# Projection stage of a four-layer graph network: one landing bank for each product, a new order of the products, and the first keys ahead of the last norm

## The chip, the cores and the metric

The kernel runs on one core of a Trainium2 chip. The metric is the device time of one launch, in microseconds (us); a kernel's time is the median of its runs. Five engines work side by side, each on its own queue of instructions, and wait for each other through semaphores: TensorE (PE in the profile, its weight loads PEld), VectorE (DVE), ScalarE (ACT), GpSimd (POOL) and SyncE (SP), which here only issues transfers.

## What the kernel computes

A node table of 4096 x 128 goes through four graph layers over one dense 4096 x 4096 adjacency matrix, each followed by a residual sum and a layer norm:

```
x = layernorm(x + relu((D^-1 A' x) W0.T + b0))          # layer 0
x = layernorm(x + relu(A (x W1) + b1))                  # layer 1
x = layernorm(x + diffusion(x) + sig(alpha) * (softmax(beta * cos_sim * A) x - x))   # layer 2
q, k, v, r = x Wq + bq, x Wk + bk, x Wv + bv, x Ws + bs # projections of layer 3
out = softmax(q k.T / sqrt(32), masked where A == 0) v  # 4 heads of 32
beta = sigmoid(concat(out, r, out - r) Wb)
x = layernorm(x + beta * r + (1 - beta) * out)
```

The change concerns the line with the projections and its seam with layer 2.

## The kernel before

The four layers run one after the other; the program is written out without loops on the chip. Layer 2 works on 16 blocks of 256 rows (`HC = 16`, `HW = 256`). In it PE, ACT and DVE are staggered over `body2(jj, b)`, a step of eight units: scores of block `jj`, turning and mixing of block `jj - 1` and, five units into the step, the last sums of block `jj - 2`, which two transposes (`nat2`) put back into natural row order. DVE then forms the residual and its mean and variance (a chain counted by the semaphore `fin2`, seven steps a block), POOL takes the root (`rstd_pool[2]`), and DVE writes the normed rows to `xb` (`x3_done`). The mixing sums alternate between the PSUM tensors `sums` and `turned[2]`; the last block, 15, has `turned[2]`.

The projection stage works on 8 products of 512 rows (`NC = 8`, `CW = 512`). PSUM has eight banks of 128 x 512: `pair[0]` and `pair[1]` (two each), `turned[0..2]` and `sums`. For product `j`:

- `turn_x3(j)` (PE, L732) transposes four 128 x 128 blocks of `xb` into `sums`; `x3t_out` (ACT, L992) copies them to `x3t[j % 2]`.
- `project_k` (PE, L739) multiplies `wk` into `turned[1]`. ACT (L1004) adds the bias and writes the high part of the keys, `k_out[:, 0]`; DVE (`low`, L1450) writes what that rounding left over, `k_out[:, 1]`.
- `project` (PE): `rows` (L747) makes values (`wv`) into `turned[0]` and skip rows (`ws`) into `turned[2]`, in natural row order, eight matmul instructions each. Then it turns the input of product `j + 1`. Then the queries (`wq`, L758) go to `turned[0]`, as soon as DVE (`plus`, L1444) has moved the values to `xa`. Then the spreads (L768): for each of the four heads two matmuls that place the head's keys, high and low part, into a bank of `pair`.
- ACT adds the bias of the queries (L1009) and copies the keys of heads 0 and 1 to `keys` (L1012); DVE takes the low part of the queries (L1450), and the keys of heads 2 and 3 (L1460).
- SP saves the skip rows (L530) and the queries (L533) to DRAM, loads a further quarter of adjacency rows for POOL's masks (L514) and the queries of the first attention block (L509).

An fp32 matmul counts as two instructions of the trace, so `wk` with 512 columns has two rows, and four blocks of `wv` have eight. PE signals each finished result through `pp_mm` (eight a product, `PPM`), ACT and DVE each taken one through `pp_act` and `pp_dve` (`PPA = 4`, `PPD = 6`). An engine's waits on these counters set the order among engines; on its own engine every instruction runs in the order written.

At the seam PE puts `turn_x3(0)` and `project_k(0)` into the last step of layer 2, ahead of the last block's two transposes. DVE finishes the whole norm of block 15 and waits for `x3_done` before it starts product 0. POOL takes the last root, makes the eight masks of the first attention block (L1146, from rows that SP loads), and goes on. After product 7 PE waits until ACT and DVE have taken everything, and attention begins with the first scores (L786).

Of the kernel before, what the change touches and what calls it, by code (L numbers as in the profile page):

```python
# [26 lines left out]
P = 128  # L27
# [66 lines left out]
def graph_layers(nc, a):  # L94
    ctx = ExitStack()
    with ctx:
# [13 lines left out]
        mix_sums = [sums, turned[2]]  # L110
        banks = [pair[0][:, 0:CW], pair[0][:, CW:QW], pair[1][:, 0:CW], pair[1][:, CW:QW]]
# [305 lines left out]
        def _(sp):  # L417
# [148 lines left out]
        def _(pe):  # L566
# [120 lines left out]
            def body2(jj, b):  # L687
                for u in range(UNITS):
# [51 lines left out]

            def project(j):
                c = j % 2

                def rows(o, w, taken):
                    wait(pe, pp_dve, PPD * (j - 1) + taken)
                    for i in range(CT):
                        mm = pe.matmul(o[:, i * P:(i + 1) * P], x3t[c][:, i * P:(i + 1) * P], w[:, :],  # L747
                                       start=True, stop=True)
                    mm.then_inc(pp_mm, 1)

                rows(turned[0], wv, 4)
# [10 lines left out]
                for h in range(HEADS):  # L762
                    if h < 2:
                        wait(pe, pp_act, PPA * (j - 1) + 3 + h)
                    else:
                        wait(pe, pp_dve, PPD * (j - 1) + 3 + h)
                    for w in range(2):
                        mm = pe.matmul(banks[h], spread[:, h, w, :], k_out[c][:, w, :], start=(w == 0), stop=(w == 1))  # L768
                    mm.then_inc(pp_mm, 1)

            lagged(pe, HC, 2, body2)

            for j in range(NC):
                if j > 0:
                    project_k(j)
# [112 lines left out]
        def _(act):  # L888
# [111 lines left out]
            def project(j):  # L1000
# [630 lines left out]
```

## Time and profile before

| | |
|---|---|
| median of 3 runs (lowest to highest) | 2044.4 us (2043.44 to 2045.3) |
| the profiled execution: its time, its span | 2045.29 us, 2043.5 us |
| busy share of the span | PE 97%, DVE 86%, ACT 65%, POOL 34% |
| mean granted clock of TensorE | 0.991 of full speed |
| layers 0 and 1, layer 2, projections, attention | to about 443, to 977, to 1034, to 2043 us |

Times of events are us from the start of the span. A row of a timeline gives start, duration, engine, line, operation, output and inputs, how many instructions it merges, and in brackets how long the engine had been idle and who released it. A row of the chain gives only the time by which the link moved the end on, so a matmul's link is shorter than its own duration, and its end is start plus that time.

### The profile page before, as it was taken

Reading aid. Unit: us, or ns where it says so; the run is one execution under the profiler, and the core shown is the slowest. Engines: PE = TensorE matmul, PEld = TensorE weight load, DVE = VectorE, ACT = ScalarE, POOL = GpSimd, SP = SyncE. Lnnn points to the kernel's source line nnn. Section 1 sums busy time; section 2 is a strip of 40 time slices with the busy share of each in tenths; the row PEclk is TensorE's granted clock in tenths of the full one; section 3 lists DMA queues with packets and bytes.
Section 4 is the critical chain, followed back from the end, with each engine's and each line's share of the span. In section 5 each row is a group of like instructions: output and inputs, shape, how many; then the busy total and the mean of one; then the engine's idle time right before and its main releaser. Section 6 shows DMA issues by size and latency. Waiting matters only on the chain.

```text
span 2043.5 us, 37443 instructions
## 1 busy us (share of the span) xinstructions
PE 1990.2 (97%) x14080; PEld 1513.2 (74%) x14080; DVE 1749.6 (86%) x3583; ACT 1334.1 (65%) x1643; POOL 698.6 (34%) x384
## 2 busy tenths in 40 slices
PE   8999989988999999999999999999999999999997
PEld 3444577867888888888767777777777777777775
DVE  5998889976888888887688999999999999999996
ACT  0000168755454544443379999999999999999996
POOL 1331242330000000000463455555555464545421
PEclk9999999998999999999999999999999999999999
DMA  9888889957777777776542222232322332322300
GB/s 365 317 298 298 303 314 344 357 220 278 260 266 271 276 263 260 261 269 198 168 145 72 90 79 71 97 99 64 101 69 78 99 90 73 93 76 79 98 13 6
DMA packets 104737, 366.69 MB, mean 179 GB/s; under 512 B 9201, under 2 KB 31217, under 8 KB 100465
## 3 DMA queue, kind: packets, MB, share of 16 engines
q1 hardware_dynamic: 103792, 362.20, 51.2%
q8 instruction: 115, 1.88, 0.4%
q0 software_dynamic: 768, 2.10, 0.3%
q14 instruction: 62, 0.50, 0.1%
HBM read 353.78 MB, written 10.49 MB: 178 GB/s over the span
## 4 chain that ended last, share of the span: by engine, by line
PE 87%; DVE 7%; POOL 3%; ACT 2%; issue 1%; DMA 0%; SPq 0%; ACTq 0%; DVEq 0%; POOLq 0%
PE turned L803 23%; PE pair L786 12%; PE sums L820 12%; PE pair L611 10%; PE turned L674 5%; PE turned L683 5%; PE sums L683 5%; DVE low L1256 3%; PE pair L576 3%; PE pair L578 3%; PE pair L577 3%; PE sums L829 1%; POOL rstd L1091 1%; POOL var_e L1089 1%; PE pair L768 1%
## 5 line engine op out<-in xcount | busy, mean ns | idle before, releaser
L803 PE MATMUL turned<-ident,score 128*128 128x128 f32 x4096 | 525.8, 275 | 0.7 <-ACT probt L1033 0.4
L1024 ACT ACTIVATE score<-score,negmax 128x2048 f32<-128x2048 f32 x256 | 512.7, 2005 | 16.0 <-DVE negmax L1496 7.2
L803 PEld LDWEIGHTS turned<-ident,score 128*128 128x128 f32 x4096 | 464.7, 142 | 73.5 <-issue 36.5
L1033 ACT COPY probt<-turned 128x512 f32<-128x512 f32 x704 | 372.2, 593 | 75.5 <-PE turned L803 71.0
L1483 DVE CUSTOM_DVE_ANT_0 score<-pair,mask 128x1024 f32<-128x1024 f32 x256 | 306.7, 1218 | 30.1 <-PE pair L786 29.1
L1483 DVE CUSTOM_DVE_ANT_0 score<-pair,xb 128x1024 f32<-128x1024 f32 x256 | 306.9, 1218 | 29.1 <-PE pair L786 29.1
L786 PE MATMUL pair<-keys,qs 128*128 128x512 f32 x1024 | 326.2, 426 | 4.1 <-DVE qmax L1483 3.1
L1089 POOL TENSOR_SCALAR var_e<-mv 128x2 f32<-128x2 f32 (+1 forms) x48 | 40.2, 837 | 810.8 <-DVE mv L1425 461.5
L1146 POOL TENSOR_SCALAR mask<-rows 128x1024 bf16<-128x1024 f32 x64 | 232.5, 3633 | 92.9 <-DMA rows<-in_adj_rows 89.3
L1146 POOL TENSOR_SCALAR xb<-rows 128x1024 bf16<-128x1024 f32 x64 | 232.5, 3632 | 72.7 <-DMA rows<-in_adj_rows 69.2
L1380 DVE SCALAR_TENSOR_TENSOR mix<-cols,dis,turned 128x256 f32<-128x256 f32 x512 | 222.1, 476 | 37.8 <-PE turned L674 36.0
L820 PE MATMUL sums<-probt,xa 128*32 128x256 f32 x4096 | 247.8, 382 | 0.2 <-DVE probt L1491 0.2
L611 PE MATMUL pair<-raw,xa 128*128 128x512 f32 x512 | 224.4, 599 | 8.4 <-DMA raw<-in_adj_cols 8.4
L1491 DVE COPY probt<-turned 128x512 f32<-128x512 f32 x320 | 207.7, 682 | 23.9 <-PE turned L803 20.1
L786 PEld LDWEIGHTS pair<-keys,qs 128*128 128x128 f32 x1024 | 166.0, 190 | 59.6 <-issue 26.9
L1222 DVE CUSTOM_DVE_ANT_0 prob<-pair,rows,scal 128x1024 f32<-128x1024 f32 x128 | 163.9, 1282 | 53.0 <-PE pair L578 53.0
L820 PEld LDWEIGHTS sums<-probt,xa 128*32 128x32 f32 x4096 | 119.5, 109 | 100.4 <-DVE att L1538 22.3
L611 PEld LDWEIGHTS pair<-raw,xa 128*128 128x128 f32 x512 | 97.7, 192 | 128.7 <-issue 120.3
L972 ACT ACTIVATE prob<-prob,negmax 128x4096 f32<-128x4096 f32 x32 | 118.9, 3715 | 111.5 <-DVE negmax L1226 111.5
L976 ACT ACTIVATE prob<-prob,nrm 128x4096 f32<-128x4096 f32 x32 | 118.9, 3715 | 66.1 <-DVE nrm L1393 66.1
L674 PE MATMUL turned<-ident,prob 128*128 128x128 f32 x1024 | 154.5, 274 | 2.1 <-ACT prob L976 1.6
L674 PEld LDWEIGHTS turned<-ident,prob 128*128 128x128 f32 x1024 | 127.5, 141 | 36.8 <-ACT prob L976 2.7
(138 smaller groups left out, 2734.8 us busy)
## 6 DMA issues: line engine op xcount, KB each, us to landing
raw<-in_adj_cols SPq DMA_DIRECT2D x128, 1024.0 KB, 5.0
rows<-in_adj_rows SPq DMA_DIRECT2D x32, 2048.0 KB, 7.6
cols<-in_adj_cols SPq DMA_DIRECT2D x128, 512.0 KB, 4.7
rows<-in_adj_rows SPq DMA_DIRECT2D x128, 512.0 KB, 4.3
qs<-q_dram SPq DMA_DIRECT2D x128, 64.0 KB
q_dram<-q_out SPq DMA_DIRECT2D x8, 512.0 KB, 3.6
rest_in<-rest_dram SPq DMA_DIRECT2D x16, 256.0 KB, 6.1
xa<-in_x SPq DMA_DIRECT2D x4, 512.0 KB, 10.8
```

Of the source, the lines that this page charges most:

```text
L611: mm = pe.matmul(o, xa[:, d], raw[:, slot(g), :, m, :], start=(t == 0), stop=(t == NT - 1))
L674: mm = pe.transpose(turned[slot][:, m * HW + i * P:m * HW + (i + 1) * P], prob[b][i][:, t * P:(t + 1) * P], ident[:, :])
L683: mm = pe.matmul(mix_sums[b][:, 0:HW], xa[:, t * D:(t + 1) * D], mix[(2 * v + s) % 4][:, m, :], start=(t == 0), stop=(t == NT - 1))
L786: mm = pe.matmul(pair[k % 2][:, half_ * CW:(half_ + 1) * CW], qs[h][:, i * P:(i + 1) * P], keys[h][:, m], start=True, stop=True)
L803: mm = pe.transpose(turned[slot][:, m * P:(m + 1) * P], score[s % 2][:, t * P:(t + 1) * P], ident[:, :])
L820: mm = pe.matmul(sums[C * m:C * m + C, 0:HW], xa[:, t * D + C * h:t * D + C * h + C], probt[:, t, :], start=(q == 0), stop=(q == QUADS - 1))
L1024: act.activation(score[s % 2][:, m], score[s % 2][:, m], ACT.Exp, bias=negmax3[:, s % 2:s % 2 + 1], accum_out=den3[:, h, half_, i:i + 1]). ...
L1033: act.copy(probt[:, 4 * q:4 * q + 4, i * P:(i + 1) * P], turned[bank_no[STEPS * jj + s, q] % 3][:, :].rearrange("p (m n) -> p m n", m=4))\
L1146: pool.tensor_scalar(masks[b][i][:, k * QW:(k + 1) * QW], rows3[k % 2][:, :], 0.0, MASKED, ALU.is_equal, ALU.mult).then_inc(mask_done, 1)
L1380: ins = dve.scalar_tensor_tensor(mix[(2 * v + s) % 4][:, m, :], cols2[v % 4][:, 2 * s + m, :], dis[:, t:t + 1], turned[slot][:, m * HW:(m ...
L1483: dve.tensor_tensor_reduce(score[s % 2][:, m], pair[k % 2][:, :], masks[b][i][:, m], float(C) ** -0.5, -3.0e38, ALU.add, ALU.max, qmax3[:, ...
L1491: dve.tensor_copy(probt[:, 4 * q:4 * q + 4, i * P:(i + 1) * P], turned[bank_no[STEPS * jj + s, q] % 3][:, :].rearrange("p (m n) -> p m n", ...
```

## The change

Every result of a product lands in a bank that no other result of the same product needs at that time, and the order on PE becomes keys, values, queries, turning, spreads, skip rows:

| result | bank before | bank after |
|---|---|---|
| turned input | `sums` | `pair[0]`, first half |
| keys | `turned[1]` | `turned[1]` |
| values | `turned[0]` | `sums` |
| queries | `turned[0]` | `turned[0]` |
| spread heads 0, 1, 2, 3 | four halves of `pair` | `turned[1]`, `pair[0]` second half, `pair[1]` first, second half |
| skip rows | `turned[2]` | `turned[2]` |

`project_kv` makes keys and values, the former also for product 0 within layer 2's last step. On DVE the norm of block 15 is taken out of that step: `finish2(15)` (residual, mean, variance) follows the keys' low part and the values of product 0, `normed2(15)` follows its last head copy. SP saves queries first and skip rows second. The diff, without the two functions that only hold moved lines (`finish2`, `normed2`) and without the old body of DVE's `project`:

```diff
@@ -108,6 +108,7 @@
         turned = [ps(f"turned{k}", [P, CW]) for k in range(3)]
         sums = ps("sums", [P, CW])
         mix_sums = [sums, turned[2]]
+        spread_to = [turned[1][:, :], pair[0][:, CW:QW], pair[1][:, 0:CW], pair[1][:, CW:QW]]
         banks = [pair[0][:, 0:CW], pair[0][:, CW:QW], pair[1][:, 0:CW], pair[1][:, CW:QW]]
 
 
@@ -527,11 +528,11 @@
             for j in range(NC):
                 b = j % 2
                 sp.wait_ge(pp_dve, PPD * j + 3)
+                sp.dma_start(q_dram[:, :, CW * j:CW * j + CW].rearrange("w p n -> p w n"),
+                             q_out[b][:, :, :].bitcast(F32)).then_inc(q_saved[b], 16)
+                sp.wait_ge(pp_dve, PPD * j + 6)
                 sp.dma_start(rest_dram[0, 2 * j:2 * j + 2, :, :].rearrange("c p n -> p c n"),
                              skip_out[b][:, :].rearrange("p (c n) -> p c n", c=2)).then_inc(skip_saved[b], 16)
-                sp.wait_ge(pp_dve, PPD * j + 4)
-                sp.dma_start(q_dram[:, :, CW * j:CW * j + CW].rearrange("w p n -> p w n"),
-                             q_out[b][:, :, :].bitcast(F32)).then_inc(q_saved[b], 16)
                 if j + 2 < HT * NQ:
                     sp.wait_ge(mask_done, j + 1)
                     load_rows3(0, j + 2)
@@ -713,10 +714,10 @@
                     if before:
                         mix_product(r - 1, (v - 1) % UNITS, 1, (parity + (v == 0)) % 2)
                     if (jj, u) == (HC + 1, 2):
-                        pe.wait_ge(fin2, FIN2 * (HC - 1))
                         turn_x3(0)
                     if (jj, u) == (HC + 1, 4):
-                        project_k(0)
+                        pe.wait_ge(fin2, FIN2 * (HC - 1))
+                        project_kv(0)
                     if u == 5 and inside(jj - 2, HC):
                         pe.wait_ge(agg2_out, jj - 1)
                         for i2 in range(HT):
@@ -727,52 +728,59 @@
             pe.wait_ge(hi_done, NC)
             def turn_x3(j):
                 pe.wait_ge(x3_done, HC // NC * (j + 1))
+                if j == 0:
+                    pe.wait_ge(sc2_out, UNITS * HC)
                 wait(pe, x3t_done, j)
                 for i in range(CT):
-                    mm = pe.transpose(sums[:, i * P:(i + 1) * P], xb[:, CW * j + i * P:CW * j + (i + 1) * P], ident[:, :])
+                    mm = pe.transpose(banks[0][:, i * P:(i + 1) * P], xb[:, CW * j + i * P:CW * j + (i + 1) * P], ident[:, :])
                 mm.then_inc(x3_turn, 1)
 
-            def project_k(j):
+            def columns(j, o, w):
+                pe.matmul(o[:, :], w[:, :], x3t[j % 2][:, :], start=True, stop=True).then_inc(pp_mm, 1)
+
+            def rows(j, o, w):
+                for i in range(CT):
+                    mm = pe.matmul(o[:, i * P:(i + 1) * P], x3t[j % 2][:, i * P:(i + 1) * P], w[:, :],
+                                   start=True, stop=True)
+                mm.then_inc(pp_mm, 1)
+
+            def project_kv(j):
                 pe.wait_ge(x3t_done, j + 1)
                 if j > 0:
-                    pe.wait_ge(pp_dve, PPD * (j - 1) + 1)
-                pe.matmul(turned[1][:, :], wk[:, :], x3t[j % 2][:, :], start=True, stop=True).then_inc(pp_mm, 1)
+                    pe.wait_ge(pp_act, PPA * (j - 1) + 3)
+                columns(j, turned[1], wk)
+                if j > 0:
+                    pe.wait_ge(pp_dve, PPD * (j - 1) + 2)
+                rows(j, sums, wv)
 
             def project(j):
-                c = j % 2
-
-                def rows(o, w, taken):
-                    wait(pe, pp_dve, PPD * (j - 1) + taken)
-                    for i in range(CT):
-                        mm = pe.matmul(o[:, i * P:(i + 1) * P], x3t[c][:, i * P:(i + 1) * P], w[:, :],
-                                       start=True, stop=True)
-                    mm.then_inc(pp_mm, 1)
-
-                rows(turned[0], wv, 4)
-                if j == 0:
-                    pe.wait_ge(fin2, FIN2 * HC)
-                rows(turned[2], ws, 3)
+                if j > 0:
+                    pe.wait_ge(pp_dve, PPD * (j - 1) + 3)
+                columns(j, turned[0], wq)
                 if j + 1 < NC:
                     turn_x3(j + 1)
-                pe.wait_ge(pp_dve, PPD * j + 2)
-                pe.matmul(turned[0][:, :], wq[:, :], x3t[c][:, :], start=True, stop=True).then_inc(pp_mm, 1)
                 if j == 0:
                     pe.wait_ge(spread_done, 1)
                 pe.wait_ge(pp_dve, PPD * j + 1)
                 for h in range(HEADS):
-                    if h < 2:
-                        wait(pe, pp_act, PPA * (j - 1) + 3 + h)
-                    else:
-                        wait(pe, pp_dve, PPD * (j - 1) + 3 + h)
+                    if j > 0 and h == 1:
+                        pe.wait_ge(pp_act, PPA * (j - 1) + 4)
+                    if j > 0 and h > 1:
+                        pe.wait_ge(pp_dve, PPD * (j - 1) + 2 + h)
                     for w in range(2):
-                        mm = pe.matmul(banks[h], spread[:, h, w, :], k_out[c][:, w, :], start=(w == 0), stop=(w == 1))
+                        mm = pe.matmul(spread_to[h], spread[:, h, w, :], k_out[j % 2][:, w, :], start=(w == 0), stop=(w == 1))
                     mm.then_inc(pp_mm, 1)
+                if j == 0:
+                    pe.wait_ge(fin2, FIN2 * HC)
+                else:
+                    pe.wait_ge(pp_dve, PPD * (j - 1) + 6)
+                rows(j, turned[2], ws)
 
             lagged(pe, HC, 2, body2)
 
             for j in range(NC):
                 if j > 0:
-                    project_k(j)
+                    project_kv(j)
                 project(j)
 
 
@@ -988,8 +996,8 @@
 
             def x3t_out(j):
                 act.wait_ge(x3_turn, j + 1)
-                wait(act, pp_mm, PPM * (j - 2) + 4)
-                act.copy(x3t[j % 2][:, :], sums[:, :]).then_inc(x3t_done, 1)
+                wait(act, pp_mm, PPM * (j - 1))
+                act.copy(x3t[j % 2][:, :], banks[0]).then_inc(x3t_done, 1)
 
             lagged(act, HC, 1, body2)
             act.wait_ge(spread_in, 16)
@@ -1002,14 +1010,14 @@
                 wait(act, pp_mm, PPM * (j - 1))
                 act.wait_ge(pp_mm, PPM * j + 1)
                 act.activation(k_out[c][:, 0, :], turned[1][:, :], ACT.Identity, bias=bk[:, :]).then_inc(pp_act, 1)
+                wait(act, q_saved[c], 8 * (j - c))
+                act.wait_ge(pp_mm, PPM * j + 3)
+                act.activation(q_out[c][:, 0, :], turned[0][:, :], ACT.Identity, bias=bq[:, :]).then_inc(pp_act, 1)
                 if j + 1 < NC:
                     x3t_out(j + 1)
-                wait(act, q_saved[c], 8 * (j - c))
-                act.wait_ge(pp_mm, PPM * j + 4)
-                act.activation(q_out[c][:, 0, :], turned[0][:, :], ACT.Identity, bias=bq[:, :]).then_inc(pp_act, 1)
                 for h in range(2):
-                    act.wait_ge(pp_mm, PPM * j + 5 + h)
-                    act.copy(keys[h][:, CW * j:CW * j + CW], banks[h]).then_inc(pp_act, 1)
+                    act.wait_ge(pp_mm, PPM * j + 4 + h)
+                    act.copy(keys[h][:, CW * j:CW * j + CW], spread_to[h]).then_inc(pp_act, 1)
 
             for j in range(NC):
                 project(j)
@@ DVE, layer 2 @@
+            def finish2(c):
...
+            def normed2(c):
...
             def body2(jj, b):
...
+                    if u == 6 and 2 <= jj <= HC:
+                        finish2(jj - 2)
+                    if u == 7 and 2 <= jj <= HC:
+                        normed2(jj - 2)
 
             lagged(dve, HC, 2, body2)
 
 
-            dve.wait_ge(x3_done, HC)
...
+            def plus(j, n, o, bias, dst):
+                dve.wait_ge(pp_mm, PPM * j + n)
+                dve.tensor_tensor(dst.rearrange("p (i d) -> p i d", d=D), o[:, :].rearrange("p (i d) -> p i d", d=D),
+                                  bias[:, :].rearrange("p (o d) -> p o d", o=1).broadcast_to([P, CT, D]), ALU.add)\
+                    .then_inc(pp_dve, 1)
+
+            def low_part(j, n, o, bias, dst):
+                dve.wait_ge(pp_act, PPA * j + n)
+                dve.scalar_tensor_tensor(dst[:, 1, :], o[:, :], bias[:, :], dst[:, 0, :].bitcast(F32),
+                                         ALU.add, ALU.subtract).then_inc(pp_dve, 1)
+
+            for j in range(NC):
+                b = j % 2
+                low_part(j, 1, turned[1], bk, k_out[b])
+                plus(j, 2, sums, bias_v, xa[:, CW * j:CW * j + CW])
+                if j == 0:
+                    finish2(HC - 1)
+                low_part(j, 2, turned[0], bq, q_out[b])
+                for h in range(2, HEADS):
+                    dve.wait_ge(pp_mm, PPM * j + 4 + h)
+                    dve.tensor_copy(keys[h][:, CW * j:CW * j + CW], spread_to[h]).then_inc(pp_dve, 1)
+                if j == 0:
+                    normed2(HC - 1)
                 wait(dve, skip_saved[b], 8 * (j - b))
+                plus(j, 8, turned[2], bias_s, skip_out[b][:, :])
```

## Rows read from the trace of the kernel before

**Rows 1.** Busy by stretch: us, PE, PEld, DVE, ACT, POOL, PEclk, DMA share, GB/s.

```profile
983.90:986.20 2.30, 0.01 (x1) 0.01 (x1) 2.26 (x5) 0.56 (x1) 2.30 (x1) 1.00 0.17 57
986.20:988.00 1.80, 1.80 (x4) 0.95 (x5) 0.53 (x1) 0.20 (x1) 1.72 (x2) 0.65 0.21 68
988.00:990.40 2.40, 2.40 (x8) 1.89 (x7) 0.81 (x2) 1.66 (x3) 2.40 (x1) 0.55 0.29 97
1002.40:1008.45 6.05, 6.05 (x34) 4.51 (x33) 3.91 (x7) 2.94 (x6) 3.23 (x2) 1.00 0.74 237
```

**Rows 2.** The chain that ended last (start, us), products 0, 1, 2 and 7.

```profile
979.14 0.86 PE turned L739 x2
...
986.19 1.57 PE turned L758 x2
987.76 3.01 PE pair L768 x8
990.77 0.86 PE turned L739 x2
...
1002.80 0.86 PE turned L739 x2
1003.66 1.78 PE turned L747 x16
1005.44 0.44 PE sums L732 x4
...
1005.88 1.12 PE turned L758 x2
1007.01 1.83 PE pair L768 x8
...
1026.95 0.87 PE turned L739 x2
```

**Rows 3.** Timeline of product 2: start, us, engine, line, operation, [idle before].

```profile
1002.64 1.02 PE L739 MATMUL turned<-x3t,wk 128*128 128x512 f32 x2
...
1003.75 0.69 ACT L1004 ACTIVATE k_out<-turned,bk 128x512 fp32r<-128x512 f32 x1 [1.03 <-PE turned L739]
...
1004.48 0.75 DVE L1450 SCALAR_TENSOR_TENSOR k_out<-turned,bk,k_out 128x512 fp32r<-128x512 f32 x1 [0.74 <-ACT k_out L1004]
1005.14 0.68 DVE L1444 TENSOR_TENSOR xa<-turned,bias_v 128x512 f32<-128x512 f32 x1
...
1005.91 0.59 ACT L992 COPY x3t<-sums 128x512 f32<-128x512 f32 x1 [1.47 <-PE sums L732]
...
1007.10 0.69 ACT L1009 ACTIVATE q_out<-turned,bq 128x512 fp32r<-128x512 f32 x1 [0.60 <-PE turned L758]
1007.69 1.06 ACT L1012 CAST keys<-pair 128x512 fp32r<-128x512 f32 x2
...
1008.49 1.28 DVE L1460 CAST keys<-pair 128x512 fp32r<-128x512 f32 x2
...
1009.01 0.47 SPq L514 DMA_DIRECT2D rows<-in_adj_rows  x1
```

**Rows 4.** Timeline of product 0: DVE's norm and POOL's first masks.

```profile
980.26 0.61 DVE L1416 TENSOR_SCALAR lin<-turned,dis 128x128 f32<-128x128 f32 x2 [3.24 <-PE turned L723]
...
981.94 0.25 DVE L1425 BATCH_NORM_AGGREGATE mv<-stats 128x2 f32<-128x6 f32 x2
...
983.38 7.36 POOL L1146 TENSOR_SCALAR mask<-rows 128x1024 bf16<-128x1024 f32 x2
```

**Rows 5.** Timeline of DVE alone, two short stretches at 983.5 and 984.5.

```profile
983.40 1.09 DVE L1431 TENSOR_SCALAR xb<-res,mv,rstd 128x128 f32<-128x128 f32 x1 [1.21 <-POOL rstd L1091]
...
984.42 0.33 DVE L1431 TENSOR_SCALAR xb<-res,mv,rstd 128x128 f32<-128x128 f32 x1
```

**Rows 6.** Timeline of the stage's end: last mask, first attention matmuls.

```profile
1026.64 3.63 POOL L1146 TENSOR_SCALAR mask<-rows 128x1024 bf16<-128x1024 f32 x1 [2.31 <-DMA rows<-in_adj_rows]
...
1034.03 1.17 PE L786 MATMUL pair<-keys,qs 128*128 128x512 f32 x4 [1.01 <-issue]
```

More of the change, by code:

```diff
@@ L1393, in norm2 @@
                 dve.tensor_tensor(nrm2[:, 2, i:i + 1], nrm2[:, 1, i:i + 1], sig2, ALU.mult).then_inc(nrm_chain, 1)
+            def finish2(c):
+                o = mix_sums[c % 2]
+                fin.round(c)
+                dve.wait_ge(nat2, c + 1)
+                for i2 in range(HT):
+                    fin.add(dve.tensor_scalar(lin2[:, i2 * P:(i2 + 1) * P], o[:, i2 * P:(i2 + 1) * P],
+                                              dis[:, HT * c + i2:HT * c + i2 + 1], None, ALU.mult))
+                fin.sync()
+                fin.link(dve.scalar_tensor_tensor(res2[:, :], xa[:, HW * c:HW * c + HW], negsig2, lin2[:, :], ALU.mult, ALU.add))
+                for i2 in range(HT):
+                    fin.add(dve.bn_stats(stats[:, i2, :], res2[:, i2 * P:(i2 + 1) * P]))
+                fin.sync()
+                for i2 in range(HT):
+                    fin.add(dve.bn_aggr(mv[:, i2, :], stats[:, i2, :]))
+                fin.done()
+            def normed2(c):
+                dve.wait_ge(fin2, FIN2 * (c + 1))
+                dve.wait_ge(rstd_pool[2], 2 * (c + 1))
+                for i2 in range(HT):
+                    ins = dve.tensor_scalar(xb[:, HW * c + i2 * P:HW * c + (i2 + 1) * P], res2[:, i2 * P:(i2 + 1) * P],
+                                            mv[:, i2, 0:1], rstd[:, i2:i2 + 1], ALU.subtract, ALU.mult)
+                ins.then_inc(x3_done, 1)
             def body2(jj, b):
@@ L1411, in body2 @@
                         mix_tiles(r + 1, 1, v, 1, c)
-                    if u == 6 and inside(jj - 2, HC):
-                        fin.round(jj - 2)
-                        dve.wait_ge(nat2, jj - 1)
-                        for i2 in range(HT):
-                            fin.add(dve.tensor_scalar(lin2[:, i2 * P:(i2 + 1) * P], mix_sums[b][:, i2 * P:(i2 + 1) * P],
-                                                      dis[:, bass.ds(HT * (jj - 2) + i2, 1)], None, ALU.mult))
-                        fin.sync()
-                        fin.link(dve.scalar_tensor_tensor(res2[:, :], xa[:, bass.ds(HW * (jj - 2), HW)], negsig2,
-                                                          lin2[:, :], ALU.mult, ALU.add))
-                        for i2 in range(HT):
-                            fin.add(dve.bn_stats(stats[:, i2, :], res2[:, i2 * P:(i2 + 1) * P]))
-                        fin.sync()
-                        for i2 in range(HT):
-                            fin.add(dve.bn_aggr(mv[:, i2, :], stats[:, i2, :]))
-                        fin.done()
@@ L1427, in body2 @@
-                    if u == 7 and inside(jj - 2, HC):
-                        dve.wait_ge(fin2, FIN2 * (jj - 1))
-                        dve.wait_ge(rstd_pool[2], 2 * (jj - 1))
-                        for i2 in range(HT):
-                            ins = dve.tensor_scalar(xb[:, bass.ds(HW * (jj - 2) + i2 * P, P)],
-                                                    res2[:, i2 * P:(i2 + 1) * P], mv[:, i2, 0:1], rstd[:, i2:i2 + 1],
-                                                    ALU.subtract, ALU.mult)
-                        ins.then_inc(x3_done, 1)
@@ L1436, in _ @@
-            lagged(dve, HC, 2, body2)
-            dve.wait_ge(x3_done, HC)
-            def project(j, b):
-                def plus(n, o, bias, dst):
-                    dve.wait_ge(pp_mm, PPM * j + n)
-                    dve.tensor_tensor(dst.rearrange("p (i d) -> p i d", d=D), o[:, :].rearrange("p (i d) -> p i d", d=D),
-                                      bias[:, :].rearrange("p (o d) -> p o d", o=1).broadcast_to([P, CT, D]), ALU.add)\
-                        .then_inc(pp_dve, 1)
-                def low(n, o, bias, dst):
-                    dve.wait_ge(pp_act, PPA * j + n)
-                    dve.scalar_tensor_tensor(dst[:, 1, :], o[:, :], bias[:, :], dst[:, 0, :].bitcast(F32),
-                                             ALU.add, ALU.subtract).then_inc(pp_dve, 1)
-                low(1, turned[1], bk, k_out[b])
-                plus(2, turned[0], bias_v, xa[:, bass.ds(CW * j, CW)])
-                wait(dve, skip_saved[b], 8 * (j - b))
-                plus(3, turned[2], bias_s, skip_out[b][:, :])
-                low(2, turned[0], bq, q_out[b])
-                for h in range(2, HEADS):
-                    dve.wait_ge(pp_mm, PPM * j + 5 + h)
-                    dve.tensor_copy(keys[h][:, bass.ds(CW * j, CW)], banks[h]).then_inc(pp_dve, 1)
@@ L1462, in _ @@
-            lagged(dve, NC, 0, project)
+                    if u == 6 and 2 <= jj <= HC:
+                        finish2(jj - 2)
+                    if u == 7 and 2 <= jj <= HC:
+                        normed2(jj - 2)
+            lagged(dve, HC, 2, body2)
+            def plus(j, n, o, bias, dst):
[3 more added lines that the diff above has]
+                    .then_inc(pp_dve, 1)
```

## The prediction

> **What bounds the kernel now.** I name the matmuls of one product (512 rows) K (keys), V (values), Q (queries), T (turning the next product's input), S (spreads) and R (skip rows). I read the page first, for the place: the projection stage is the some 57 us (977 to 1034) between the third graph layer and attention, so only a stall on the chain there can count. The chain of waits comes next, because it says which engine sets the stage's end. In product 2 every link is PE: K 0.86, V and R together 1.78, T 0.44, Q 1.12, S 1.83, sum 6.03 us [rows 2]. From the end of product 1's K (990.77 + 0.86 = 991.63) to that of product 7 (1026.95 + 0.87 = 1027.82) are 36.19 us, 6.03 each, so product 2 stands for all of them. PE is the bound, and the one link that holds more than work is Q: it has K's shape, yet takes 1.12 and not 0.86. The timeline says why: values land in `turned[0]`, queries want the same bank, and DVE moves the values out only from 1005.14 to 1005.82, after the low part of the keys (1004.48), which waits for ACT [rows 3]. So a product is 5.77 us of work and 0.26 of waiting.
>
> Product 0 is the exception: from the end of its K (979.14 + 0.86 = 980.00) to that of the next are 11.63 us [rows 2]. DVE runs the last row block's norm ahead of the first keys: lin2 at 980.26, mean and variance until 982.19, POOL's root, after which its first mask starts at 983.38 [rows 4], the two `xb` writes from 983.40 to 984.75 [rows 5]. Only then do keys and values leave PSUM, and PE stands idle from 983.9 to 986.2. Behind that idle time the granted clock is 0.65 and then 0.55 of full speed, and 1.00 in a later product [rows 1]; Q takes 1.57 and S 3.01 [rows 2].
>
> **A product in the middle.** The change adds no instruction; it gives each result a bank that is free earlier and moves R to the end. PE's work stays K 0.86, V 0.89 (half of 1.78), Q 0.86, T 0.44, S 1.83, R 0.89: 5.77 us. I walk through the waits from the start of K:
> - S needs the low part of the keys. Before, K starts at 1002.64 and the low part ends at 1004.48 + 0.75 = 1005.23, 2.59 later [rows 3]. S is due at 0.86 + 0.89 + 0.86 + 0.44 = 3.05: 0.46 to spare.
> - The next K waits, newly, until ACT has taken head 0's keys out of `turned[1]`. ACT starts 0.25 after K's 0.86 of work (1003.75 against 1002.64 + 0.86), so `q_out` runs from 2.61 + 0.25 = 2.86 to 3.55, the turned input to 4.14 and head 0 to 4.73 (0.59 each). The next K is due at 5.77: 1.0 to spare. All of PE stands behind that wait.
> - DVE has 0.75 + 0.68 + 0.75 + 1.28 + 0.68 = 4.14 us a product, ACT 0.69 + 0.69 + 0.59 + 1.06 = 3.03 [rows 3]: neither is the bound. The skip rows leave DVE at 5.77 + 0.25 + 0.68 = 6.7, 0.9 into the next product, whose keys come to DVE 1.84 into it.
>
> So six steps fall from 6.03 to 5.77: 36.19 - 34.62 = 1.57 us. At the other bound a wait as long as the old one stays, and this term is nothing.
>
> **Product 0.** V now goes ahead of the two transposes of the last row block. PE from the end of K (980.00): V 0.89, those transposes 0.22 (half of T), Q 0.86, T 0.44, S 1.83, R 0.89, K 0.86: the next K would end 5.99 later in place of 11.63, and the next S would start 2.19 after that, 8.18 after 980.00. Work starts some 0.16 ahead of what these ends say (K lasts 1.02 on the timeline and 0.86 in the chain), so S is due at 988.0.
> R must wait for the last block's mean and variance, which free `turned[2]`. On DVE they follow the low part of the keys, which starts 0.82 after K's end (1004.48 against 1003.66), and the values: 980.82 + 0.66 + 0.60 = 982.08 (1004.48 to 1005.14 is the first step, 1.28 for two copies less 0.68 the second), then 1.93 (980.26 to 982.19 before), 984.01 [rows 2 to 4]. PE comes to R at 980.00 + 0.89 + 0.22 + 0.86 + 0.44 + 1.83 - 0.16 = 984.08: the wait is over, by less than 0.1.
> DVE then has the low part of the queries 0.75, two heads 1.28, the norm's two writes 0.68, the skip rows 0.68 and the next low part of the keys 0.75, 4.14 in all and some 0.1 less for overlap: 984.01 + 4.04 = 988.05. S of product 1 is due at 988.0: DVE is level with PE, and what the norm's writes lose here is lost outright.
>
> What they lose is the unknown cost. POOL's first two masks, 3.68 each (7.36 for both), now start at 984.01 + 1.19 = 985.2 (983.38 against 982.19 before) [rows 4], and the two writes fall at 985.9, inside the first. Before, the first write took 1.09 beside a mask that had started 0.02 ahead of it, and the second 0.33 with the same mask still running [rows 5]. The price is between nothing (the second row) and the wait for the mask to end, 985.2 + 3.68 - 985.9 = 3.0. I take 0.75, the first row's excess: same instruction, same position, same neighbour.
> The Trainium skill speaks against the change here: "SBUF — State Buffer", section "Who interferes with whom", says that a VectorE instruction in a two-port mode and a GpSimd instruction take a shared pair of ports for the whole instruction, the second waiting until the first is done. By that rule these writes would lose 3.0 and not 0.75, and the sum below would be 4.9 and not 7.2; the trace disagrees as far as it goes, since 1.09 and 0.33 both ended inside a mask of over 3.6 us.
>
> With 0.75 the gain is 11.63 - 5.99 - 0.75 = 4.89 us. The clock is part of it: the longest stop PE now has is this 0.75, against 2.3 before the fall [rows 1], so I leave it at 1.00.
>
> **The end.** Before, attention's first matmul starts at 1034.03 [rows 6], 6.21 after the end of K of product 7. Afterwards that product has no T: S starts at 2.63 (the low part, again just level), R ends at 5.35, but DVE stands behind it: low part of the queries from 3.60, two heads, then the skip rows, 3.60 + 0.75 + 1.28 + 0.68 = 6.31, and 0.06 until PE starts (1005.82 to 1005.88 is the like [rows 2, 3]). 6.37 - 0.86 = 5.51: gain 0.70. If DVE's steps overlapped it would be 0.9, and if one more wait of 0.26 came in, 0.44.
>
> **SP and POOL.** The query save moves ahead of the skip save, which now waits for DVE's last result; behind it on SP stand the next row quarter for POOL's mask and the small query loads. That load moves from 6.4 after K (1009.01 [rows 3]) to about 6.7 + 0.4 = 7.1. The last mask ends at 1026.64 + 3.63 = 1030.27 [rows 6], 15.5 after product 5's K starts (1027.82 - 1.02 - 2 x 6.03 = 1014.74); afterwards 16.2, while attention starts 2 x 5.77 + 6.37 = 17.9 after it: 1.7 to spare, and that mask is the last to be read. The save of the last row block waits for the later norm (about 987) and holds back product 0's two saves; their buffers are next written in product 2. PE's waits ahead of product 0 ask for work that was over before the stage. So nothing for all of these; without its cover, each us by which the last mask is late costs at most one.
>
> **Sum.** 4.89 + 1.57 + 0.70 = 7.2 us. The profiled execution took 2045.29 us, 1.8 more than its span: a span of 2043.5 - 7.2 = 2036.3 and a time of 2038.1. The median of the runs is 0.9 under it: 2044.4 - 7.2 = 2037.2 us.
>
> **The rivals.**
> - *The wait only moves.* PE stays on its 6.03 us a product because some bank or the keys' low part is late again. For it: two margins are level (product 1, product 7). Against: 0.46 and 1.0 in the middle. It loses 1.57: 2038.8.
> - *A whole mask.* The norm's writes wait until POOL's first mask is done: 3.0 in place of 0.75. PE would stand as long as before the fall of the clock, and the like costs Q 1.57 - 0.86 and S 3.01 - 1.83, 1.9 us [rows 1, 2]. 7.2 - 2.25 - 1.9 = 3.0: 2041.4. For it: 1.09 where 0.34 is usual; against: 0.33 inside a mask [rows 5]. This is what the skill's rule gives.
> - *Nothing gained.* Product 0 keeps a stop as long as the old one at another place, such as R behind the last block's norm, where the margin is 0.1, with the low clock behind it: the 4.89 goes and 2.3 is left at most, 2042.1 to 2044.4.
> - *Slower: the low clock stays.* If product 1's stop drops the clock and the short stops of the new order keep it there, each product costs up to 5.77 more at the half level (1.2 instead of 2.4 GHz). Two products of that, 11.5, use up the 7.2 and pass 0.2%: 2044.4 - 7.2 + 11.5 = 2048.7. For it: a fall follows idle time in this very stage. Against: before, after 2.3 us of idling, it was back at 1.00 by product 2 and stayed there though every product held a 0.26 wait [rows 1, 2].
>
> **How the numbers follow.** The forecast has 0.69, the moved wait 0.14, the whole mask 0.08, nothing gained 0.05, slower 0.04. A measurement of this kernel can tell about 0.2%, 4.1 us, from no change, so faster means under 2040.3: forecast and moved wait, 0.83. The mask and nothing gained are within: 0.13. The forecast alone, with the price of the writes from 0 to 1.5, has 2036.3 to 2038.2. The range takes in the moved wait and the whole mask, and on the low side the free writes with the better end: 2035.8 to 2041.5.
>
> **What the changed profile would show.** Right: the ends of K 5.77 apart; Q as long as K; 5.7 to 6.9 us between the first two; no stretch of the stage with a clock under 1.00; skip rows as DVE's last work ahead of attention. Wrong: S waiting for DVE in the middle products (the moved wait), an `xb` write of several us in the norm (the mask), PE idle ahead of product 0's R.

## The result, and the profile after

The kernel after takes 2036.5 us (median of 6 runs, 2035.9 to 2038.3), the kernel before, on the same chip, 2044.3 (6 runs). The ratio is 0.9962, with a 95% interval of 0.9950 to 0.9975: 7.8 us faster where 7.2 were forecast. A second set of runs gave 0.9963 (0.9951 to 0.9976). The profiled execution took 2036.59 us with a span of 2034.8, so 1.8 lie outside it, as before.

The span is 8.7 shorter. I measure the stage from the end of product 0's K to attention's first matmul, since layers 0 to 2, which the change leaves alone up to its seam, put that K at different times in different kernels (977.7 to 980.1 in the traces here). Before, this is 1034.03 - 980.00 = 54.03 us [rows 2, 6], after it is 1025.27 - 978.93 = 46.34: 7.69 from the stage. The other 1.01 is the earlier K (1.07, from 980.00 to 978.93) less 0.06 that attention took more; no step of the change accounts for it, and among kernels with the same program up to that K it lies as far apart (977.99 with the three unused matmuls ahead of Q, 980.00 before).

The chain of waits of the kernel after (start, us), products 0, 4 and 7, beside [rows 2]; S has two rows now, as its first head goes to `turned[1]`. Counted by their K, the product that [rows 2, 3] and the prediction call 2 (K at 1002.80) is product 3; the middle products have the same links, so no sum hangs on it.

```profile
978.07 0.86 PE turned L739 x2
978.93 0.89 PE sums L743 x8
...
981.34 0.46 PE turned L771 x2
981.80 1.39 PE pair L771 x6
983.19 0.91 PE turned L743 x8
984.09 0.86 PE turned L739 x2
...
1001.48 0.86 PE turned L739 x2
1002.34 0.89 PE sums L743 x8
1003.23 0.86 PE turned L739 x2
1004.09 0.44 PE pair L735 x4
1004.53 0.47 PE turned L771 x2
1005.00 1.39 PE pair L771 x6
1006.39 0.89 PE turned L743 x8
1007.28 0.86 PE turned L739 x2
...
1018.88 0.86 PE turned L739 x2
...
1021.49 0.60 PE turned L771 x2
```

Q (1003.23) takes as long as K, 0.86: the wait for the bank is gone. The first two K end at 978.93 and 984.95, 6.02 apart in place of 11.63. From there to product 7's K (1018.88 + 0.86 = 1019.74) are 34.79, 5.80 a product in place of 6.03. From that K to attention's first matmul are 5.53 in place of 6.21. The sum is 5.61 + 1.40 + 0.68 = 7.69.

The table by stretch (columns as in [rows 1]) shows a clock of 1.00 and PE without a pause, in product 0 too (the last row is product 4):

```profile
982.00:985.00 3.00, 3.00 (x18) 2.21 (x17) 2.93 (x9) 1.09 (x4) 1.86 (x3) 1.00 0.02 5
985.00:988.00 3.00, 3.00 (x19) 2.29 (x18) 2.84 (x6) 1.94 (x4) 2.92 (x2) 1.00 0.54 192
1002.34:1008.14 5.80, 5.80 (x34) 4.44 (x34) 4.08 (x6) 2.83 (x5) 3.63 (x1) 1.00 0.73 248
```

DVE in product 0, from its timeline, beside [rows 4, 5]:

```profile
982.63 0.25 DVE L1416 BATCH_NORM_AGGREGATE mv<-stats 128x2 f32<-128x6 f32 x2
...
984.63 0.82 DVE L1423 TENSOR_SCALAR xb<-res,mv,rstd 128x128 f32<-128x128 f32 x2
...
985.97 0.74 DVE L1460 SCALAR_TENSOR_TENSOR k_out<-turned,bk,k_out 128x512 fp32r<-128x512 f32 x1
```

and POOL's first mask, from its own:

```profile
984.07 3.65 POOL L1154 TENSOR_SCALAR mask<-rows 128x1024 bf16<-128x1024 f32 x1
```

The variance is there at 982.88, ahead of R (983.19 in the chain). Both `xb` writes together take 0.82, well inside the mask. The low part of product 1's keys ends at 986.71, and S, due at 987.14 in the chain, does not wait.

The end of the stage, from the timeline, beside [rows 6]:

```profile
1021.26 3.63 POOL L1154 TENSOR_SCALAR mask<-rows 128x1024 bf16<-128x1024 f32 x1 [2.56 <-DMA rows<-in_adj_rows]
...
1024.48 0.69 DVE L1454 TENSOR_TENSOR skip_out<-turned,bias_s 128x512 f32<-128x512 f32 x1
...
1025.27 1.17 PE L794 MATMUL pair<-keys,qs 128*128 128x512 f32 x4 [0.90 <-issue]
...
1026.10 1.22 DVE L1497 CUSTOM_DVE_ANT_0 score<-pair,mask 128x1024 f32<-128x1024 f32 x1 [0.92 <-DVE qmax L1479]
```

The skip rows are DVE's last work before attention, and PE waits 0.90 for them. The last mask ends at 1024.89, before the first masked scores start (1026.10).

### The profile page after: what moved, and what is told of

It reads as the page before. It is cut to its first block, busy times and chain, and to the rows that moved or that the text cites. A ratio compares the mean times of both kernels' runs of the same rounds, so it can differ in the third digit from the quotient of the medians.

```text
span 2034.8 us, 37436 instructions
## 1 busy us (share of the span) xinstructions
PE 1985.5 (98%) x14080; PEld 1510.5 (74%) x14080; DVE 1750.3 (86%) x3583; ACT 1333.1 (66%) x1643; POOL 698.7 (34%) x384
## 4 chain that ended last, share of the span: by engine, by line
PE 86%; DVE 7%; POOL 3%; ACT 2%; issue 1%; DMA 0%; SPq 0%; ACTq 0%; DVEq 0%; POOLq 0%
PE turned L811 22%; PE pair L794 12%; PE sums L828 12%; PE pair L612 10%; PE turned L675 5%; PE turned L684 5%; PE sums L684 5%; DVE low L1264 3%; PE pair L579 3%; PE pair L577 3%; PE pair L578 3%; PE sums L837 1%; POOL rstd L1099 1%; POOL var_e L1097 1%; PE turned L739 1%
```

## The experiments

The theory: 5.6 of the 7.7 us come from product 0, where DVE's norm no longer stands ahead of the keys and the values, so that PE neither stops nor loses its clock; the rest is the freed bank of Q and the shorter end. The rivals: the clock alone, or the norm's place alone, or the banks alone would have given it.

**One part undone: the norm.** The kernel after, with the last norm back ahead of product 0 on DVE:

```diff
             lagged(dve, HC, 2, body2)
+            finish2(HC - 1)
+            normed2(HC - 1)
...
                 plus(j, 2, sums, bias_v, xa[:, CW * j:CW * j + CW])
-                if j == 0:
-                    finish2(HC - 1)
...
-                if j == 0:
-                    normed2(HC - 1)
```

> The changed kernel with one part undone: the last block's norm (finish2(15), normed2(15)) stands ahead of product 0 on DVE again; banks and order of products stay new. Theory A (product 0's gain is the norm's stop on PE plus the low clock behind it): S of product 0 must wait for the keys' low part, which waits for the norm; PE stops for about 4.1 us after T, the clock falls behind that, and the time from the end of product 0's K to that of product 1 goes from 6.02 us back to 11.5 to 12; the later steps stay at 5.80; in all about 2042.4 us. The first xb write stands next to the start of POOL's first mask again and takes about 1.09. Rival B (the banks make the gain and the norm is hidden behind V, Q and T): under 1.5 us lost, 2036.5 to 2038.

Measured: 2042.7 us (10 runs), ratio to before 0.9995 (0.9986 to 1.0004), so nothing that can be told from no change. The stage takes 52.15, 1.9 less than before, which this interval leaves open. The first two K end 11.87 apart (979.06 and 990.93), later ones 5.80. PE's timeline:

```profile
985.52 0.70 PE L771 MATMUL turned<-k_out,spread 128*128 128x512 f32 x2 [4.05 <-DVE k_out L1460]
```

and the table by stretch, with PE's clock in the third column from the right:

```profile
984.00:986.00 2.00, 0.48 (x2) 0.47 (x3) 2.00 (x5) 0.00 (x0) 2.00 (x1) 1.00 0.19 65
986.00:988.00 2.00, 2.00 (x6) 1.57 (x6) 0.69 (x2) 1.18 (x2) 1.92 (x2) 0.53 0.23 87
```

PE stands 4.05 us, and the half clock follows. Banks and order without the moved norm give back only the six later steps and the end.

**One part alone: the norm.** The kernel before, with only the norm moved on DVE, its two halves placed as in the kernel after (behind the values, and behind product 0's head copies); the lines that hold the two halves, and take them out of layer 2's last step, are left out here:

```diff
...
-            dve.wait_ge(x3_done, HC)
...
                 plus(2, turned[0], bias_v, xa[:, bass.ds(CW * j, CW)])
+                if j == 0:
+                    finish2(HC - 1)
...
                     dve.tensor_copy(keys[h][:, bass.ds(CW * j, CW)], banks[h]).then_inc(pp_dve, 1)
+                if j == 0:
+                    normed2(HC - 1)
```

> The kernel before with one part alone: on DVE finish2(15) follows product 0's values and normed2(15) its last head copy; banks and order of products stay old, so R is still ahead of T, Q and S. Theory A (the norm's move pays only if R, which needs turned[2] free of it, goes to the end): PE stops in front of R for about 2.9 us, the clock falls behind it, and the first two K end 10.8 to 11.7 apart (before 11.63): 2043.4 to 2044.4 us. Rival (the norm's place on DVE is the gain by itself): the first two K 6 to 7 apart, 2039 to 2040 us.

Measured: 2043.9 us (10 runs), 0.9999 (0.9990 to 1.0008). PE's timeline at R, and the clock behind it:

```profile
981.71 2.08 PE L747 MATMUL turned<-ws,x3t 128*128 128x128 f32 x8 [2.89 <-DVE mv L1408]
```

```profile
982.00:984.00 2.00, 2.00 (x10) 2.00 (x10) 0.18 (x1) 0.00 (x0) 1.87 (x2) 0.50 0.00 0
984.00:986.00 2.00, 2.00 (x6) 1.11 (x5) 0.51 (x1) 0.59 (x1) 2.00 (x1) 0.50 0.03 8
```

In the old order R follows the values directly and stands 2.89 us for the variance; the half clock comes with it, and the first two K end 12.10 apart (977.72 and 989.82), more than before and more than expected. So neither part is worth anything in product 0 without the other: the moved norm needs R at the end of the product, and R at the end needs the moved norm.

**The clock's share.** The kernel before, with three unused matmuls ahead of product 0's Q, so that PE stands less:

```diff
                 pe.wait_ge(pp_dve, PPD * j + 2)
+                if j == 0:
+                    for n in range(3):
+                        pe.matmul(banks[3], wk[:, :], x3t[c][:, :], start=True, stop=True)
                 pe.matmul(turned[0][:, :], wq[:, :], x3t[c][:, :], start=True, stop=True).then_inc(pp_mm, 1)
```

In the trace they run from 981.67 to 984.41, while DVE writes the last normed rows, the low part of the keys and the values. PE's timeline of the kernel before shows where it stands in product 0: 1.13 us ahead of R, for the variance, and 2.35 ahead of Q.

```profile
982.24 1.16 PE L747 MATMUL turned<-ws,x3t 128*128 128x128 f32 x8 [1.13 <-DVE mv L1425]
...
986.19 1.57 PE L758 MATMUL turned<-x3t,wq 128*128 128x512 f32 x2 [2.35 <-DVE xa L1444]
```

> The kernel before with three idle-time matmuls (wk times the input, 0.86 us each, into the last bank of pair, overwritten by the spreads) in front of product 0's Q, where PE stood still for 2.3 us. Nothing else changes and the result does not use them. Theory A (the idle time lets the clock fall, and that is 1.9 us of product 0's 11.63): clock 1.00 in the stage, Q 0.9 and S 1.8, less some 0.2 by which the fillers run over: the first two K about 9.9 apart, 2042.6 us. Rival (the clock has another cause, or the slow Q and S are waits): Q and S stay near 1.6 and 3.0, 2044.3 us or more.

Measured: 2042.9 us (10 runs), 0.9997 (0.9988 to 1.0006). The stage's table:

```profile
982.00:984.00 2.00, 2.00 (x6) 0.76 (x4) 1.96 (x4) 0.45 (x1) 2.00 (x1) 1.00 0.18 61
984.00:986.00 2.00, 2.00 (x7) 1.20 (x7) 0.73 (x2) 0.65 (x2) 1.92 (x2) 1.00 0.22 66
```

The clock stays at 1.00 (0.65 and 0.55 before), and the first two K end 10.03 apart (977.99 and 988.02): 1.6 of product 0's 5.61 is the clock, the rest is mainly the two stops. The time does not show it: its interval reaches from 2.5 us faster to 1.2 slower, and so holds both the 1.6 and nothing.

**The price of the mask.** The kernel before, with one wait on POOL, so that its first mask does not start beside the norm's writes:

```diff
             pool.wait_ge(mix_done, 2 * UNITS * HC)
+            pool.wait_ge(x3_done, HC)
             masks3(0, 0, range(HT * NQ))
```

> The kernel before, with POOL waiting until both xb writes of the last norm are done before it starts its first masks. Theory (the mask's start costs the first write 0.75): both writes take 0.33 to 0.35, the low part of the keys, the values and so the queries of product 0 come 0.75 earlier, PE stops 1.55 instead of 2.3, and 11.63 us between the ends of the first two K become 10.9 if the clock falls as before, about 9.3 if a stop of this length leaves it at 1.00. Rival (the first write is long for another reason, such as the wait for the root or the transposes on PE): it stays near 1.09 and the 11.63 stay. Time: 2043.9 less 0.7 to 2.3.

Measured: 2041.6 us (8 runs), 0.9987 (0.9976 to 0.9998). DVE's timeline, PE's, and the table by stretch:

```profile
982.74 0.60 DVE L1432 TENSOR_SCALAR xb<-res,mv,rstd 128x128 f32<-128x128 f32 x2 [1.21 <-POOL rstd L1091]
```

```profile
984.78 1.12 PE L758 MATMUL turned<-x3t,wq 128*128 128x512 f32 x2 [1.60 <-DVE xa L1445]
```

```profile
984.00:986.00 2.00, 1.22 (x4) 0.69 (x5) 1.33 (x3) 0.05 (x1) 2.00 (x1) 1.00 0.24 74
```

Both writes take 0.60 in place of 1.35: the 0.75 is the mask's, and only that of a mask that starts with the write. PE stops 1.60 in place of 2.35, and now the clock stays at 1.00. The first two K end 9.28 apart (979.34 and 988.62) in place of 11.63: 0.75 less of a stall was worth 2.35, since 1.60 of clock came with it. One line gives 2.3 of the 7.69 us of the stage.

**The place of R.** The kernel after, with R ahead of S in every product and the waits renumbered to fit:

```diff
+                if j == 0:
+                    pe.wait_ge(fin2, FIN2 * HC)
+                else:
+                    pe.wait_ge(pp_dve, PPD * (j - 1) + 6)
+                rows(j, turned[2], ws)
                 if j == 0:
                     pe.wait_ge(spread_done, 1)
...
-                if j == 0:
-                    pe.wait_ge(fin2, FIN2 * HC)
-                else:
-                    pe.wait_ge(pp_dve, PPD * (j - 1) + 6)
-                rows(j, turned[2], ws)
...
```

> The changed kernel with one thing undone: R stands in front of S again in every product (DVE still takes the skip rows last). In product 0 R waits for the last block's mean and variance. Theory A (moving R to the end is what hides the norm behind S): PE stops in front of R for 1.7 us, the first two K are 7.8 us apart if the clock stays and 9.5 or more if it falls, later ones 5.80 as before: 2038.3 or about 2040 us. Rival (the place of R is indifferent once the banks are separate): 6.0 apart, 2036.5 us.

Measured: 2039.0 us (7 runs), 0.9973 (0.9962 to 0.9984). PE's timeline and the table:

```profile
984.12 1.16 PE L743 MATMUL turned<-ws,x3t 128*128 128x128 f32 x8 [1.60 <-DVE mv L1416]
```

```profile
984.00:986.00 2.00, 1.88 (x12) 1.75 (x13) 0.70 (x2) 0.22 (x1) 1.68 (x3) 1.00 0.00 0
```

R stands 1.60 for the variance, the clock stays, and the first two K end 7.84 apart in place of 6.02. The stage takes 48.65 in place of 46.34. So R's place at the end is what covers the variance.

**The bank of Q.** The kernel after, with the queries in the values' bank, as they shared one before:

```diff
-                    pe.wait_ge(pp_dve, PPD * (j - 1) + 2)
+                    pe.wait_ge(pp_dve, PPD * (j - 1) + 3)
                 rows(j, sums, wv)
...
-                if j > 0:
-                    pe.wait_ge(pp_dve, PPD * (j - 1) + 3)
-                columns(j, turned[0], wq)
+                pe.wait_ge(pp_dve, PPD * j + 2)
+                columns(j, sums, wq)
...
```

ACT and DVE read the queries from `sums` as well.

> The changed kernel with queries put back into the bank of the values (both in sums), so that Q waits until DVE has moved the values; the order stays keys, values, queries, turning, spreads, skip rows. Theory A (the own banks carry this order): Q starts 3.25 after K in place of 1.75, each of eight products is 1.5 us longer, 7.3 apart, and with 12 us lost it is at 2048 us or more, slower than before. Rival (the banks are a detail, the order alone makes the gain): products 5.8 to 6.1 apart, under 2039 us.

Measured: 2048.7 us (10 runs), 1.0023 (1.0014 to 1.0032), 12.1 more than the unchanged kernel after on the same chip. The chain, product 2:

```profile
992.86 0.70 ACT k_out L1011
993.56 0.02 issue
993.58 0.75 DVE k_out L1459
994.34 0.61 DVE xa L1453
994.94 0.04 issue
994.99 1.13 PE sums L739 x2
```

PE's queries now stand behind ACT's high part, DVE's low part and the move of the values, 1.33 us a product from product 2 on; ACT, DVE and PE share the chain, and the first two K end 7.34 apart (978.12 and 985.46). In the old order V and R together, and T, covered the same three steps but for 0.26 [rows 2]; with R moved away the bank costs far more than it did. Order and banks are one change.

**What the end leaves.** Two kernels that start attention earlier. In the first, the first quarter of the scores waits for ACT alone, and only the second for DVE's heads; in the second, two unused matmuls stand behind seven of the first eight quarters as well:

```diff
                 wait(pe, sc3_out, NQ * s + k - 1)
+                if (jj, h, i, k) == (0, 0, 0, 1):
+                    pe.wait_ge(pp_dve, PPD * (NC - 1) + 5)
...
             pe.wait_ge(pp_act, PPA * NC)
-            pe.wait_ge(pp_dve, PPD * NC)
```

```diff
                 mm.then_inc(sc3_mm, 1)
+                if jj == 0 and h == 0 and (i, k) > (0, 0):
+                    for n in range(2):
+                        pe.matmul(turned[0][:, :], keys[h][:, 0:P], keys[h][:, 0:CW], start=True, stop=True)
```

> The changed kernel, and attention's first quarter of scores waits only for ACT's takings of product 7, the second also for DVE's two head copies, none for the skip rows. Theory (in the changed kernel 0.93 us lie between DVE's last skip rows and its first masked scores, because PE waits for the skip rows too): the first masked scores start within 0.15 us of the end of the skip rows, 0.8 us earlier, and attention keeps its length: about 2035.7 us. Rival (the 0.8 is given back, because ACT's exponentials or the masks set the pace of the first tile): the first exponential no earlier against the stage's end, 2036.5 us.

> The early scores of e4 plus two unused matmuls (0.23 us each, keys times keys into turned[0]) behind each of the first eight quarters of scores but one, where PE waits for DVE. Theory A (e4's 0.87 us were real and its execution lost them because the clock fell to half in attention's first tiles): clock 1.00 there, attention 1008.7 us from its first masked scores, 0.8 to 0.9 under the changed kernel on the same chip, about 2035.5 us. Rival (the first tiles are set by ACT and DVE, so the early start and the clock are worth nothing): within 0.3 us of the changed kernel.

Beside the second, the unchanged kernel after on the same chip, for the spread:

> The changed kernel once more, unaltered, beside the three others on one chip, as their yardstick: 2036.5 us, 46.3 us from the end of product 0's K to attention's first matmul. Theory: attention's first 15 us hold PE only half busy, and in some executions the granted clock falls there (it did in e3 and e4, not in the first profile of the changed kernel), which makes attention some 0.8 us longer. Rival: the spread of the runs comes from the layers before, and this execution's attention is 1008.7 us long whatever its clock.

Measured: 2036.2 us (5 runs), 0.9957 (0.9944 to 0.9971) for the first; 2035.9 (5 runs), 0.9957 (0.9945 to 0.9970) for the second; 2036.6 (5 runs, 2036.1 to 2038.4), 0.9963 (0.9951 to 0.9976) for the unchanged one. From the end of product 0's K to the first masked scores are 47.17 in the kernel after, 46.30 in the first and 46.33 in the second: the 0.9 that DVE waited for PE is gone in both. The intervals overlap, so it is not shown that either is faster than the kernel after.

The profile shows why the times are less clear than the stage. The table by stretch of attention's first tiles, in the kernel after,

```profile
1028.00:1032.00 4.00, 2.32 (x7) 0.89 (x6) 3.96 (x8) 1.01 (x1) 0.00 (x0) 1.00 0.82 237
1032.00:1036.00 4.00, 2.77 (x14) 1.91 (x15) 3.74 (x9) 3.72 (x6) 2.98 (x1) 1.00 0.23 93
```

in another execution of the same kernel,

```profile
1028.00:1032.00 4.00, 2.39 (x6) 0.89 (x6) 3.97 (x9) 0.00 (x0) 0.00 (x0) 0.90 0.59 170
1032.00:1036.00 4.00, 3.82 (x9) 2.15 (x10) 3.85 (x8) 3.82 (x3) 2.54 (x1) 0.50 0.45 164
```

and in the one with the unused matmuls there:

```profile
1028.00:1032.00 4.00, 3.80 (x15) 2.07 (x13) 3.96 (x10) 2.41 (x3) 0.11 (x1) 1.00 0.92 316
```

DVE masks the scores without a pause (3.96 of 4.00), and PE is busy for little more than half of the time (2.32). In some executions the clock then falls to 0.50 for several us, in others not: six of the eleven profiled executions here have such a fall. From the first masked scores to the end of the span are 1008.20 to 1008.74 in the five without one, the kernel after and that with the unused matmuls among them (1008.70 each). With one it is 1008.64 in the kernel before, where the fall lasts under 4 us, and, with falls of some 7 to 10 us, 1008.95 with the norm first, 1009.31 in the second execution of the kernel after, 1009.45 with the three matmuls ahead of Q, 1009.68 in the early one without matmuls and 1009.88 with R ahead of S. So the longer falls go with 0.25 to 1.2 us more than in the kernel after.

That is not the whole spread between runs. The second execution of the kernel after has a span 1.8 longer than the first: 0.61 of it lies behind the first masked scores, and 1.15 ahead of the K of product 0, which ends at 980.08 in place of 978.93.

## Why the prediction was right, and where it was not

The forecast case came about, for its reasons, with two of its terms off in opposite directions: the stage gave 7.69 where 7.16 were summed, 0.72 more in product 0, 0.17 less in the six steps and 0.02 less at the end.

- *Product 0, 4.89 forecast, 5.61 measured.* The walk of PE gave 5.99 between the K, and 6.02 came out. The term that failed is the 0.75 for the writes of the norm. It was taken from the write of before that started 0.02 after a mask [rows 5], on the ground that instruction, position and neighbour were the same. The position was not: the writes now start 0.56 into the mask (984.63 against 984.07), and both take 0.82 where both take 0.60 ahead of the mask in the kernel with the late masks, 0.2 for the pair. With the norm alone moved they came while the second of the two masks was running and took 0.63. Why the start of a mask costs more than its middle was not tried. The row to take was the second of [rows 5], 0.33, which also lay inside a running mask. The account of product 0 before leaves out the 1.13 that PE stands ahead of R; as the gain is taken from the whole 11.63, the sum is the same.
- *DVE level with PE in product 1.* It was forecast to end at S's due time with nothing lost, so that any loss would count outright. From the variance (982.88) to the end of the low part (986.71) DVE took 3.83 with the 0.2 in it, where 4.04 were forecast without a loss: the overlap between DVE's instructions was put at 0.1 and is larger. S was due at 987.14 less the 0.16 by which work starts ahead of the chain's ends, 0.27 later: even the 0.2 cost nothing.
- *R of product 0, a margin under 0.1.* The variance came at 982.88 and R in the chain starts at 983.19, so with the 0.16 taken off 0.15 was to spare. R took 0.91 in place of 0.89. With so little to spare, that this step held is in part luck. The kernels in which R stands earlier show what this margin is worth: 1.60 of standing with R ahead of S, 2.89 with R behind V when the norm alone is moved.
- *Six steps, 1.57 forecast, 1.40 measured.* The waits vanished as walked through, with the margins there. S takes 1.86 (0.47 + 1.39) in place of the 1.83 of before, and six times 0.03 is the whole difference. Why S takes 0.03 more with its first head in `turned[1]` was not tried.
- *The end, 0.70 forecast, 0.68 measured.* S of product 7 waits 0.14 for the low part (0.60 against 0.46 in product 0), and DVE ends last, as said.
- *The last mask, 1.7 to spare forecast.* This missed, and cost nothing. Its rows are asked for 7.2 after product 5's K starts, as forecast (7.1), but the mask starts 6.95 after that (1014.31 to 1021.26) in place of 5.56 before (1021.08 to 1026.64): they came 1.4 later than the working allowed. So the mask ends 0.4 ahead of attention's first matmul, still 1.2 ahead of the first masked scores and earlier yet against those that read it, the last of the first eight quarters.
- *The clock.* It stays at 1.00 in the whole stage. The forecast named 1.9 for it only in a rival, as the cost in Q and S; the kernel with the filled stop puts it at 1.60.

Of the rivals, the moved wait did not appear: no middle product has a wait on the chain. The whole mask did not either: a write that starts with the mask loses 0.75 of the mask's 3.65, two that start 0.56 into it lose 0.2, and two inside the second mask 0.03. The Trainium skill, "SBUF — State Buffer", section "Who interferes with whom", has a VectorE instruction in a two-port mode and a GpSimd instruction exclude each other for the whole instruction. No write here waited for a mask to end; whether the rule applies to these writes stays open, since no run shows in which mode they ran. The prediction gives two gains under it, 4.9 for the writes' wait alone and 3.0 with a fall of the clock behind that wait. That the 0.75 belongs to the mask is shown by the one wait on POOL that removes it. Nothing gained and the low clock that stays did not come either; the first was near, as the two halves of the change, each alone, gave it in product 0.

## What to carry to other kernels

A wait is priced with what follows it: cutting 0.75 from a stop of 2.35 us gave 2.35, because the clock no longer fell behind it, so look at the row of granted clock behind each stop of PE before pricing it. Banks and order must be changed together, with the slow producers (here the variance) under the matmuls that need nothing from them; each half of this change was worth nothing in product 0 alone, and one undone bank cost 12.1 us. And the contention that a row shows can hang on the moment at which the two instructions meet, as here (0.75 at the mask's start, 0.2 within it): look for a row with the same offset, not only the same neighbour.

## What the runs showed of the hardware

Stops of PE of 1.60 us, in two kernels, left the granted clock at 1.00, and so did stops of 1.05 to 1.33 in each product of the kernel with the shared bank; stops of 2.35, 2.89 and 4.05 were followed by stretches at 0.50 to 0.65 of it, that is with the clock at its lower level, 1.2 instead of 2.4 GHz, for all or most of the time. And PE does not have to stand still in one piece: busy for 2.3 to 2.8 of each 4 us in attention's first tiles, it kept 1.00 in one execution and fell to 0.50 in another of the same kernel. What decides between the two was not tried. With the unused matmuls PE was busy 3.80 of 4 us there and the clock stayed at 1.00 in the one execution profiled, but it stayed there in four kernels without them too, so this does not show that they held it.
